# First tiles of each layer multiply by the fp32 QKV weights as loaded, weight splits run in later slots, and the run-in has 38 steps

## The diff under test

The run-in has 38 steps. The first attending tile of each layer, and a keys-only tile ahead of it, are "raw": their QKV product is one fp32 product with x and W as they are, without a split of either. W has one fp32 buffer of all six pieces in place of a ring of four; the pieces of the next layer are loaded once the first attending tile and the splits have used them. The splits of a layer's W, layer 0 too, run in the slot in which its first attending tile is y (VectorE's last two in the slot behind). x_high and x_low have two buffers in place of three, and xn and xnT share memory with pr and pT. Cut to its core:

```diff
-RUN_IN = 40
+RUN_IN = 38
-HEAD_STEPS = 8
+HEAD_STEPS = RUN_IN - SEG
+        self.raw = self.first_asks
+        self.first_split = not self.raw and all(t.raw for t in before)
 # recurrence
             for t in range(STEPS):
                 tanhs(first, t)
-                if t - SPLITS in range(PIECES * QUARTERS):
-                    pieces_of_w.split_high(act, *divmod(t - SPLITS, QUARTERS))
-            act.wait_ge(shared.x0_in, len(EDGES))
-            shared.high_done.inc(shared.high_part(TILES[0]))
...
-                if t - SPLITS - QUARTERS in range(PIECES * QUARTERS):
-                    pieces_of_w.split_low(dve, *divmod(t - SPLITS - QUARTERS, QUARTERS))
 # SyncE
-                if y is not None and y.last and not y.final:
-                    for n in range(ahead_of(y.l + 1), min(ahead_of(y.l + 2), DEPTH * PIECES)):
-                        pieces_of_w.load(sp, n)
+                if x is not None and x.first_asks and not x.final:
+                    for c in range(PIECES):
+                        pieces_of_w.low_ready(sp, x.l, c)
+                        pe_mm.wait(sp, x, c + 1)
+                        pieces_of_w.load(sp, x.l + 1, c)
 # TensorE, qkv
+                if y.raw:
+                    ins = nc.tensor.matmul(mm[bank(y, c)][:, :], whole(y, k), wq_raw[:, c, k, :], start=(k == 1), stop=(k == 0))
+                    if k == 0:
+                        pe_mm.inc(ins)
+                    return
                 for n, (x_part, w_part) in enumerate(((x_high, wq_high), (x_high, wq_low), (x_low, wq_high))):
                     ins = nc.tensor.matmul(mm[bank(y, c)][:, :], x_part[:, place, k, :], w_part[:, c, k, :], start=(k == 1 and n == 0), stop=(k == 0 and n == 2))
 # ScalarE, order of a slot
                 square(k, 3)
-                split_w(x, slice(0, 1), late=True)
...
                 take_turned(k, 3)
-                split_w(x, slice(1, None), late=True)
                 take_o(x, 1)
-                split_w(y, slice(0, 2))
+                split_w(y, 0)
+                split_w(y, 1)
                 take_turned(y, 0)
+                split_w(y, 2)
                 take_turned(y, 1)
+                split_w(y, 3)
                 normalised(x, 0)
...
                 take_v(y, 5)
-                split_w(y, slice(2, None))
+                split_w(y, 4)
+                split_w(y, 5)
                 mask_seed(y, 2)
 # VectorE, order of a slot
                 rot_mul(k, 3)
-                split_w(x, slice(0, 1), late=True)
+                split_w(x, 4)
                 fin_add(k, 1)
...
                 fin_add(y, 1)
-                split_w(x, slice(1, 2), late=True)
-                split_w(x, slice(2, 3), late=True)
+                split_w(x, 5)
                 fin_scale(y, 1)
                 add_attention(x, 0)
                 add_attention(x, 1)
...
                 rot_sum(y, 2)
                 standardise(x)
+                split_w(y, 0)
+                split_w(y, 1)
                 fin_add(y, 2)
                 v_before(y)
                 rot_sum(y, 3)
-                split_w(y, slice(0, 1))
+                split_w(y, 2)
                 fin_add(y, 3)
+                split_w(y, 3)
                 mult(x, 2)
                 mult(x, 3)
                 fin_scale(y, 3)
                 mult(x, 4)
                 mult(x, 5)
-                split_w(y, slice(1, None))
                 mult(x, 0)
```

More of the change, by code:

```diff
@@ L29 @@
 PIECES, PIECE = 6, 512
-STAGES = 4
 HG = 4
@@ L73 @@
 STARTS = (RUN_IN - SEG, RUN_IN)
-SPLITS, QUARTERS = 16, 4
-HEAD_STEPS = 8
+HEAD_STEPS = RUN_IN - SEG
 WARM = 16
@@ L178, in __init__ @@
         self.xb = sb("xb", [P, KT * (SPAN + 2)])
-        self.x_high, self.x_low = (sb(name, [P, 3, KT, TILE], F32R) for name in ("x_high", "x_low"))
+        self.x_high, self.x_low = (sb(name, [P, 2, KT, TILE], F32R) for name in ("x_high", "x_low"))
         self.kT = sb("kT", [P, 2, HEADS // 2, 3 * WINDOW])
@@ L184, in __init__ @@
         self.cleared, self.x0_in = sem("layers_cleared"), sem("x0_in")
-        self.high_done, self.low_done = Count(sem("high_done"), lambda tile: (1,)), Count(sem("low_done"), lambda tile: (1,))
+        self.high_done, self.low_done = Count(sem("high_done"), lambda tile: () if tile.raw else (1,)), Count(sem("low_done"), lambda tile: () if tile.raw else (1,))
     def shifted(self, c):
@@ L190, in high_part @@
     def high_part(self, tile):
-        return self.nc.scalar.activation(self.x_high[:, tile.i % 3, :, :], self.shifted(tile.c), ACT.Identity)
+        return self.nc.scalar.activation(self.x_high[:, tile.i % 2, :, :], self.shifted(tile.c), ACT.Identity)
     def low_part(self, tile):
-        return self.nc.gpsimd.tensor_tensor(self.x_low[:, tile.i % 3, :, :], self.shifted(tile.c), self.x_high[:, tile.i % 3, :, :], ALU.subtract)
+        return self.nc.gpsimd.tensor_tensor(self.x_low[:, tile.i % 2, :, :], self.shifted(tile.c), self.x_high[:, tile.i % 2, :, :], ALU.subtract)
     def clear_edges(self, signal):
@@ L255, in lstm_stage @@
         wx_in, wh_in = [sem(f"wx_in{k}") for k in range(KT)], [sem(f"wh_in{k}") for k in range(KT)]
-        blanked, ended, again_edged, again_high, again_low = sem("blanked"), sem("ended"), sem("again_edged"), sem("again_high"), sem("again_low")
+        blanked, ended, again_edged = sem("blanked"), sem("ended"), sem("again_edged")
         bias_ready, wx_ready, cleared, bits_set = sem("bias_ready"), sem("wx_ready"), sem("cleared"), sem("bits_set")
@@ L309, in _ @@
             shared.clear_edges(shared.x0_in)
-            shared.high_done.wait(pool, TILES[0], 1)
-            shared.low_done.inc(shared.low_part(TILES[0]))
             pool.wait_ge(flag_set, 1)
@@ L314, in _ @@
             with pool.If(apart_ > 0):
-                shared.low_done.wait(pool, TILES[0], 1)
                 with pool.Fori(0, SEGS - 1):
@@ L322, in _ @@
                 shared.clear_edges(again_edged)
-                pool.wait_ge(again_high, 1)
-                shared.low_part(TILES[0]).then_inc(again_low, 1)
-                pool.wait_ge(again_low, 1)
         @block.tensor
@@ L392, in _ @@
                     pe.sem_clear(go_pe)
-                pe.wait_ge(again_low, 1)
+                pe.wait_ge(again_edged, len(EDGES))
         @block.scalar
@@ L432, in _ @@
                     act.sem_clear(go_act)
-                act.wait_ge(again_edged, len(EDGES))
-                shared.high_part(TILES[0]).then_inc(again_high, 1)
-                act.wait_ge(again_high, 1)
         @block.vector
@@ L579, in layer_stage @@
         Wo, W1, W2 = dram
-        wq_high, wq_low = pieces_of_w.high, pieces_of_w.low
+        wq_high, wq_low, wq_raw = pieces_of_w.high, pieces_of_w.low, pieces_of_w.raw
         wo = wo_[:, :].rearrange("p (k n) -> p k n", n=DIM)
@@ L605, in layer_stage @@
         rsd = sb("rsd", [P, 1])
-        xn = sb("xn", [P, DIM])
-        xnT = sb("xnT", [P, KT, TILE])
+        xn = pr[:, 0, 0:DIM]
+        xnT = pT[:, 0, 0:KT * TILE].rearrange("p (k t) -> p k t", k=KT)
         def pb(name):
@@ L672, in own, with whole @@
             return own_columns(buf)[:, k, x.c * TILE + k + x.lo:(x.c + 1) * TILE + k]
+        def whole(y, k):
+            return own_columns(xa)[:, k, y.c * TILE:(y.c + 1) * TILE]
         def before_edge(buf, n):
@@ L722, in layer_stage, with used_before @@
         U_ORDER = [2, 3, 4, 5, 0, 1]
[L724 to L730, removed]
+        def used_before(l, c):
+            return [t for t in TILES if t.l == l and t.last][0], c + 1
         def bank(y, c):
             return y.pieces.index(c) % 2
-        def ahead_of(l):
-            return l * PIECES + STAGES
         @block.sync
@@ L765, in split_x @@
             def split_x(tile):
+                if tile.raw:
+                    return
                 high_done.wait(pool, tile, 1)
@@ L886, in qkv @@
                     if c == y.pieces[0]:
-                        low_done.wait(pe, y, 1)
-                    if y.first or y.first_asks:
-                        pe.wait_ge(pieces_of_w.low_done, y.l * PIECES + c + 1)
+                        if not y.raw:
+                            low_done.wait(pe, y, 1)
+                        elif y.l:
+                            x_in.wait(pe, TILES[SLOTS.index((y.l - 1, y.c))], 2)
+                        else:
+                            pe.wait_ge(shared.x0_in, len(EDGES))
+                    if y.raw:
+                        pieces_of_w.raw_ready(pe, y.l, c)
+                    if y.first_split:
+                        pieces_of_w.low_ready(pe, y.l, c)
                     n = y.pieces.index(c)
@@ L894, in qkv @@
                         act_mm.wait(pe, y, PIECES - 1 + n, back=1)
-                place = y.i % 3
+                place = y.i % 2
+                if y.raw:
+                    ins = nc.tensor.matmul(mm[bank(y, c)][:, :], whole(y, k), wq_raw[:, c, k, :], start=(k == 1), stop=(k == 0))
+                    if k == 0:
+                        pe_mm.inc(ins)
```

(54 more changed lines are left out.)

## What the kernel has to compute

```python
def reference(x, cond, Wx, Wh, b, Wqkv, q_scale, k_scale, Wo, ln_g, ln_b, W1, b1, W2, b2):
    y = lstm(x, h0=cond)                       # 1024 dependent steps, h and c of 256
    for i in range(6):
        s = shift_tokens(y)                    # second half of the columns, one token later
        q, k, v = split(s @ Wqkv[i], 3)        # 256 x 3072; 16 heads of 64
        q, k = rotary(l2norm(q) * q_scale[i]), rotary_inverse(l2norm(k) * k_scale[i])
        o = softmax(8 * q @ k.T, own and previous window of 64, causal) @ v
        y = o @ Wo[i] + y
        a, g = split(layernorm(shift_tokens(y)) @ W1[i] + b1[i], 2)
        y = (a * gelu(g)) @ W2[i] + b2[i] + y
    return x + y
```

## The kernel as it stood

| what | value |
| --- | --- |
| time, median of 3 | 963.14 us (960.91 to 963.6) |
| profiled execution, its own time | 963.0 us |
| its span on the slowest core | 961.2 us |
| TensorE matmul busy | 842.8 us, 88% |
| ScalarE busy | 653.6 us, 68% |
| VectorE busy | 639.5 us, 67% |
| GpSimd busy | 464.1 us, 48% |
| chain that ended last, by engine | PE 43%, ACT 33%, DVE 13%, issue 7% |

### Its profile

How to read it: one execution, slowest core, us unless ns; L and a number is a source line. 1 busy time by engine, 2 the same in 40 slices (tenths; PEclk the granted TensorE clock), 3 DMA queues, 4 the chain that set the end, 5 groups by cost and what they waited for, 6 DMA issues and landing times.

```text
span 961.2 us, 27919 instructions; the slowest of 8 cores (956.2 to 961.2 us)
## 1 busy us (share of the span) xinstructions
PE 842.8 (88%) x11207; PEld 680.0 (71%) x11207; DVE 639.5 (67%) x1611; ACT 653.6 (68%) x1813; POOL 464.1 (48%) x592
## 2 busy tenths in 40 slices
PE   6677777778899999999998999989999999999987
PEld 3455555555778777878877888768787778777866
DVE  3556665555666778676678666796778677867761
ACT  1334433332797788779787977887788778877882
POOL 1000011114555768765575556676656665666530
PEclk8999999999899999999999999999999999999999
DMA  5230111200000004220013300032102410121000
GB/s 142 91 98 25 56 60 47 80 19 3 1 2 1 2 1 133 61 78 3 1 40 120 112 2 1 10 124 106 34 2 89 146 36 2 45 103 37 6 8 6
DMA packets 11430, 46.45 MB, mean 48 GB/s; under 512 B 1440, under 2 KB 2720, under 8 KB 10016
## 3 DMA queue, kind: packets, MB, share of 16 engines
q1 hardware_dynamic: 11152, 44.43, 14.5%
q10 hardware_dynamic: 144, 0.18, 0.1%
HBM read 44.21 MB, written 0.39 MB: 46 GB/s over the span
## 4 chain that ended last, share of the span: by engine, by line
PE 43%; ACT 33%; DVE 13%; issue 7%; POOL 2%; DMA 2%; DVEq 0%; SPq 0%; POOLq 0%; ACTq 0%
ACT pr L1196 15%; PE st L1008 8%; PE mm L897 5%; PE ports L334 5%; PE st L984 4%; PE st L975 4%; PE tt L910 3%; ACT pT L1130 3%; ACT raw L1130 3%; ACT L1196 2%; PE dd L960 2%; PE vv L1008 2%; ACT state L404 2%; ACT sq L1156 2%; ACT tcell L412 2%
## 5 line engine op out<-in xcount | busy, mean ns | idle before, releaser
L794 POOL TENSOR_TENSOR turned<-raw,rotl 128x256 f32<-128x256 f32 x176 | 134.5, 784 | 153.6 <-issue 98.5
L897 PE MATMUL mm<-wq_high,x_high 128*128 128x512 f32 x280 | 125.9, 450 | 7.3 <-issue 3.3
L1196 ACT ACTIVATE pr<-st,nb,qn 128x128 f32<-128x128 f32 x264 | 118.2, 497 | 0.4
L897 PE MATMUL mm<-wq_low,x_high 128*128 128x512 f32 x280 | 111.9, 400 | 0.0
L897 PE MATMUL mm<-wq_high,x_low 128*128 128x512 f32 x280 | 111.7, 399 | 0.0
L303 POOL TENSOR_SCALAR xa<-hT 128x20 f32<-128x20 f32 x64 | 16.7, 291 | 196.1 <-DVE hT L477 196.1
L334 PE MATMUL ports<-wh,hT 128*32 128x128 f32 x1136 | 48.5, 280 | 57.1 <-DVE hT L477 52.6
L404 ACT ACTIVATE state<-ports 128x128 f32<-128x128 f32 x72 | 20.0, 278 | 114.2 <-PE ports L334 102.8
L334 PEld LDWEIGHTS ports<-wh,hT 128*32 128x32 f32 x1136 | 30.1, 109 | 89.7 <-issue 88.0
L805 POOL TENSOR_TENSOR qn<-ss,power 128x8 f32<-128x8 f32 x44 | 87.0, 1976 | 3.7
L346 PE MATMUL of_x<-wx,xs 128*32 128x256 f32 x1152 | 81.2, 390 | 4.9 <-DVE wx L487 4.3
(11 more groups left out here) (148 smaller groups left out, 2311.0 us busy)
## 6 DMA issues: line engine op xcount, KB each, us to landing
wq_stage<-in_Wqkv SPq DMA_DIRECT2D x36, 512.0 KB, 4.0
w<-in_W SPq DMA_DIRECT2D x5, 1408.0 KB, 6.6
wo<-in_Wo SPq DMA_DIRECT2D x5, 1024.0 KB, 5.7
w<-in_W SPq DMA_DIRECT2D x5, 768.0 KB, 4.2
w<-in_W SPq DMA_DIRECT2D x2, 704.0 KB, 4.2
wx<-in_Wx SPq DMA_DIRECT2D x2, 512.0 KB, 7.5
wh<-in_Wh SPq DMA_DIRECT2D x2, 512.0 KB, 12.0
wo<-in_Wo SPq DMA_DIRECT2D x2, 512.0 KB, 4.4
```

The costliest lines, as they stand in the source:

```text
L794: ins = nc.gpsimd.tensor_tensor(dst[:, :, a, :], src[:, :, 1 - a, :], tab[:, :, a, :].broadcast_to([P, 8, HALF]), ALU.mult)
L897: ins = nc.tensor.matmul(mm[bank(y, c)][:, :], x_part[:, place, k, :], w_part[:, c, k, :], start=(k == 1 and n == 0), stop=(k == 0 and n = ...
L1196: ins = nc.scalar.activation(pr[:, q % 2, n * TILE:(n + 1) * TILE], columns(st_of[q], n), ACT.Exp, bias=nb[:, at:at + 1], scale=qn[:, x.b, ...
```

## A guess before measuring

Behind the recurrence, one chain through ScalarE's exponentials and TensorE's output projection and feed-forward products was taken to bound the kernel. Sum: 963.1 - 5.4 - 4.7 - 11.6 + 11.5 + 2 + 4 = 959 us, range 950 to 970.

## Timing with the edit

The edit cost 1.2% of the run time.

The changed kernel took 975.58 us (median) against 963.37 us before: ratio 1.0121, 95% interval 1.0093 to 1.0148, so 1.2% slower. In one execution of the changed kernel, here called disturbed, the cores of one die ran at a lower granted clock (0.81 to 0.83) and it took 1065.24 us; the median counts it, the ratio does not.

The account below looks back on a forecast made before the run.

Parts of the forecast that it names:

- Two fewer run-in steps: In the recurrence: a step takes 2.72 us, so two fewer save 5.4 us.
- Layer 1 begins 4.7 us earlier: Where layer 1 begins: a low split of 1.14 us and a weight-transfer wait of 3.60 us go, saving 4.7 us.
- ScalarE's high splits leave the chain at four boundaries: At four layer boundaries: high splits hold 2.9 us of the chain at each, so 11.6 us are saved.
- VectorE's two splits stand ahead of the addition: In each first slot: two pieces split before the addition TensorE awaits add 2.3 us, 11.5 us at five boundaries.
- Raw products: At the boundaries: a raw piece takes 1.9 us against 1.55 us; some 0.4 us a boundary is unhidden, adding 2 us.
- The first tile alone: While the first tile runs alone: nothing hides its six raw pieces and the splits moved from the recurrence, adding 4 us.
- The strongest way to the other side: At each boundary: moved splits and raw products on the chain lose 2 us more, giving 969 us; slower by over 0.3%: 0.27.

## Looking back

### Why the prediction was wrong

Forecast were 959 us and a gain; measured were 975.6 us and a loss of 1.2%. The main cause: the splits of W, which the change put into the slot of each layer's first tile, stand there on the chain that sets the time, and the kernel loses more by them than the old places cost. Intervals are times between the LayerNorm statistics of two neighbouring tiles, on core 5 where no other is named. The five that hold the first half of a new layer's first slot (the boundary intervals) fell by 8.9 us in sum; the five behind them rose by 22.6 us. With both engines' splits cut from 1024 to 128 columns and all else kept, the kernel took 956.0 us in place of 975.6 us, and those five gave back 19.4 of the 22.6 us.

Two fewer run-in steps save 5.4 us: right. From the first to the last cell tanh the recurrence took 193.1 us against 199.0 us in the mean of the eight cores, 5.9 us less, and two steps of 2.71 us are 5.4 us; the 7.6 us on core 5 hold some scatter of the cores.

Layer 1 begins 4.7 us earlier without a low split and the 3.60 us wait for a weight transfer: wrong. The first boundary interval fell from 40.5 to 39.8 us (from 41.3 us on five of the eight cores). The wait is gone, but the row of a chain names what ended last, not how far behind the next one was. The slower raw products of a keys-only and a first tile took its place: from 350 to 395 us they hold 31.5% of the changed kernel's chain, and with the raw product cut to 1.37 us a piece the interval was 38.4 us. The cut gives back 1.4 of the missing 4.0 us; what holds the rest was not tried.

ScalarE's high splits leave the chain at four boundaries, 11.6 us: here the sum failed. They did leave it there (the boundary intervals of layers 2 to 5 fell by 2.2, 1.5, 2.2 and 2.2 us, 8.1 us), but the change deletes no split of layers 1 to 5, it moves them. I booked the removal, and put what ScalarE's splits cost in their new places at nothing. Two of the six now stand ahead of the last mask and the copy of kT, for 2.00 us, and the exponentials wait for both. ScalarE's splits cost 10.7 us in the five intervals behind the boundaries: 169.3 us in sum with only VectorE's cut, 158.5 us with both. Some 7 us of it are those two (cut to an eighth, they gave back 1.45 us in an interval in which the clock had not fallen in either kernel); the rest fits the split between two turns, for which the feed-forward products wait 0.9 us (0.16 us with both engines' splits cut), but was not tried alone. This missing term is most of the 16.6 us by which the sum was off.

VectorE's two splits stand ahead of the addition that TensorE's next turn waits for, 11.5 us: the mechanism was right, its size was 8.6 us (with VectorE's splits alone cut, the five intervals sum to 169.3 us in place of 177.9 us). But it is another sum than the one I made. The splits hold TensorE for 2.43 us, yet without a fall of the clock only 0.65 us of it counts in an interval (34.8 to 34.2 us with the addition put first), since ScalarE, which has a split of its own between two turns, then holds back the normalised tile: the feed-forward products began 5.7 us after the statistics with the splits first and the clock not fallen, 4.9 us with the addition first and 3.7 us in the kernel before. The rest is TensorE's clock, which I had left out: in three of the five slots the granted clock fell to about 0.5 behind the idle time, and twelve feed-forward products took 3.83 us in place of 2.94 us. With the addition first the kernel took 967.6 us, and the clock fell in none of the five slots.

Raw products, one fp32 product in place of three fp32r ones, cost 2 us: too small. The trace has 1.72 us a piece against 1.40 us; I had 1.9 against 1.55, so the difference per piece was about right, 0.3 us. But that 0.4 us of it would show at a boundary came from no row. With a raw product shortened to 1.37 us a piece the boundary intervals fell by 4.7 us. There, work that had filled gaps came onto the chain once the others' share of it had shrunk.

The first tile alone, whose raw pieces and splits nothing hides, 4 us: near. From the last cell tanh to its statistics it took 50.3 us against 45.2 us in the mean of the eight cores, 5.1 us more; with the splits cut 3.9 us of it went, with the raw product shortened 0.5 us.

The strongest way to the other side, moved splits on both engines' parts of the chain, was what happened, and the size was near: the intervals of each boundary, the one ahead and the one behind, rose by 2.7 us where it counted 2 us. Its 969 us was 7 us short mostly because it added this to the 959 us, which already booked gains at the boundaries; with only the two steps less and the first tile's 4 us beside it, 963.1 - 5.4 + 4 + 10 gives 972 us.

### What to carry to other kernels

When a change moves work from one place of an engine's order to another, write two terms: what the old place gives back and what waits behind the new place. Put moved work behind the instruction that another engine waits for, not ahead of it: two lines changed over were worth 8 us of 976 here, with no instruction less. And a wait read from the chain is worth at most the distance to the next engine's finish (here 4.7 us were booked and 0.7 to 1.5 us came), so look for who comes second before it is booked as a gain.

### What the hardware showed that I had not expected

TensorE's granted clock fell to the 1.2 GHz level behind an idle time of only 2.4 us, in slots that had run at 1.00 until then, which added 1.4 to 1.6 us to a slot. It was not the idle time alone. Counted over five slots on each of eight cores, with the same 2.42 to 2.45 us of it the clock fell in 25 of 40 in the changed kernel, in 32 of 40 with shorter raw products, and in 15 of 40 with two of ScalarE's splits cut; there it fell in four of five slots on two cores and in none on three others, core 5 among them. With 2.00 us of it, and more products in the slot, it fell in 7 of 40; with at most 0.93 us, as with the addition first, in none of 40. What decides between equal gaps is left open. On core 4 of the changed kernel the five intervals were 36.1, 34.2, 34.8, 36.4 and 36.4 us, with the clock fallen in the first, fourth and fifth, and on core 5 in the first, second and fourth, so two cores of one execution lose it in different slots.
